# Order of the six leaf gathers, and the share of VectorE in the first tree's up products, in the last batch of a fused transformer block

## The edit

In the last batch, the three leaf numbers of q, k and v are cast by one instruction, after all three are picked, and the three up rows are gathered directly after it, followed by the down rows of q, k and v. Before, each tree had its own cast, and the order was up q, up k, down q, down k, up v, down v. All 16 up products of tree q are done by DVE (before: 9 by DVE, 7 by GpSimd), so GpSimd has no step up0 any more; its step up2 comes ahead of weigh0. DVE's first products of tree v come ahead of its last sum of tree k, as those of k came ahead of q's before.

```diff
-    ("Pool", "up1"): 59, ("Pool", "weigh0"): 61, ("Pool", "weigh1"): 62, ("Pool", "up2"): 63, ("Pool", "weigh2"): 66,
+    ("Pool", "up1"): 59, ("Pool", "weigh0"): 61, ("Pool", "weigh1"): 62, ("Pool", "up2"): 60, ("Pool", "weigh2"): 66,
...
     if b == B - 1:
-        return (7, 10, 0) if t < 3 else (8, 8, 4)
+        return ((0, 10, 0), (7, 10, 0), (7, 10, 0), (8, 8, 4))[t]
...
-                if t != 1:
+                if t in (0, 3):
                     first_product(t)
                 links[0] += 1
                 nc.vector.reduce_sum(hid_ps[:, t, n:LW], w[:, n:LW, :], axis=AXX).then_inc(S["dve_link"], 1)
-                if t == 0:
-                    first_product(1)
-                dve.wait_ge(S["up_ready"], 4 * b + t)
-                link(nc.vector.reduce_sum(hid_ps[:, t, 0:n], w[:, 0:n, :], axis=AXX))
+                if t < 2:
+                    first_product(t + 1)
+                if n:
+                    dve.wait_ge(S["up_ready"], 4 * b + t - 1)
+                    link(nc.vector.reduce_sum(hid_ps[:, t, 0:n], w[:, 0:n, :], axis=AXX))
...
+                elif k == "gather_up01" and last:
+                    pool.wait_ge(S["picked"], 4 * b + 3)
+                    nc.gpsimd.tensor_copy(idx[:, 0:3], chosen[:, 0:3]).then_inc(S["idx_ready"], 3)
+                    pool.wait_ge(S["idx_ready"], 4 * b + 3)
+                    for t in range(3):
+                        gather_up(b, t)
                 elif k == "gather_up01":
                     gather(b, 0)
                     gather(b, 1)
...
                 elif k == "gather_up2":
 
-                    gather(b, 2)
+                    if not last:
+                        gather(b, 2)
...
                 elif k[:2] == "up":
-                    if (b, k) != (B - 2, "up3"):
+                    if (b, k) not in ((B - 2, "up3"), (B - 1, "up0")):
                         up(b, int(k[2]))
```

## What the kernel has to compute

```python
def _fff(x, nw, nb, w1, b1, w2, b2, act):
    node = jnp.zeros(x.shape[:2], dtype=jnp.int32)
    for _ in range(DEPTH):                        # DEPTH = 8
        logit = jnp.einsum('bsd,bsd->bs', x, nw[node]) + nb[node]
        node = 2 * node + 1 + (logit > 0).astype(jnp.int32)
    leaf = node - NN                              # 0 .. 255
    h = act(jnp.einsum('bsd,bsdl->bsl', x, w1[leaf]) + b1[leaf])
    return jnp.einsum('bsl,bsld->bsd', h, w2[leaf]) + b2[leaf]

q = _fff(xn, q_...)   ; k = _fff(xn, k_...)   ; v = _fff(xn, v_...)    # relu
att = softmax(q @ k.T / sqrt(D))
y = xn + att @ v
return y + _fff(y, f_...)                                              # gelu
```

## Where the time went without the edit

| | before |
|---|---|
| median of 3 runs | 679.15 us (678.81 to 680.03) |
| the profiled execution, its own time | 679.74 us |
| the span of its trace | 677.5 us |
| PE busy | 608.1 us, 90% of the span |
| DVE busy | 450.5 us, 66% |
| ACT busy | 394.6 us, 58% |
| POOL busy | 280.4 us, 41% |
| chain that ended last | PE 65%, POOL 16%, DVE 7%, ACT 6%, issue 3%, DMA 2% |

### Profiler output for the unedited kernel

How to read it: one execution, slowest core, us unless ns; L and a number is a source line. 1 busy time by engine, 2 the same in 40 slices (tenths; PEclk the granted TensorE clock), 3 DMA queues, 4 the chain that set the end, 5 groups by cost and what they waited for, 6 DMA issues and landing times.

```text
span 677.5 us, 10771 instructions
## 1 busy us (share of the span) xinstructions
PE 608.1 (90%) x4122; PEld 536.2 (79%) x4122; DVE 450.5 (66%) x799; ACT 394.6 (58%) x837; POOL 280.4 (41%) x267
## 2 busy tenths in 40 slices
PE   5899999999999999898999999989999998865664
PEld 3688888999998989777988898777989897744554
DVE  1666656777776776776777777776778776842833
ACT  2765555677664555866556855957557755521541
POOL 3210002021110207996162438876161548944832
PEclk9999999999999999998999999999999999975795
DMA  9710000020100008130030045300300052103812
GB/s 200 218 33 1 1 0 1 1 63 32 32 1 1 1 2 320 31 99 1 1 129 1 1 147 239 118 13 1 126 4 1 5 222 99 66 1 128 352 51 119
DMA packets 21401, 48.52 MB, mean 72 GB/s; under 512 B 1508, under 2 KB 14696, under 8 KB 17256
## 3 DMA queue, kind: packets, MB, share of 16 engines
q0 software_dynamic: 4608, 34.74, 13.6%
q1 hardware_dynamic: 16024, 12.79, 7.1%
q10 hardware_dynamic: 720, 0.33, 0.2%
HBM read 47.59 MB, written 0.26 MB: 71 GB/s over the span
## 4 chain that ended last, share of the span: by engine, by line
PE 65%; POOL 16%; DVE 7%; ACT 6%; issue 3%; DMA 2%; ACTq 0%; POOLq 0%; DVEq 0%
PE ps_s L428 24%; PE ps_av L428 20%; PE ps_ring L648 13%; POOL leaf L1417 6%; PE ps_m L428 4%; PE ps_ring L428 3%; POOL leaf L1421 3%; ACT prob L977 2%; POOL leaf L1458 2%; DVE chunk_max L1268 2%; POOL ct_lo L1386 1%; DVE pt_lo L1062 1%; ACT pt_hi L905 1%; DMA leaf<-up_f_dram,idx 1%; POOL leaf L1399 1%
## 5 line engine op out<-in xcount | busy, mean ns | idle before, releaser
L905 ACT CAST pt_hi<-ps_ring 128x512 fp32r<-128x512 f32 x256 | 144.5, 590 | 149.5 <-PE ps_ring L648 147.3
L1062 DVE TENSOR_TENSOR pt_lo<-ps_ring,pt_hi 128x512 fp32r<-128x512 f32 x256 | 170.4, 686 | 63.2 <-ACT pt_hi L905 63.1
L648 PE MATMUL ps_ring<-ident,prob 128*128 128x128 f32 x1024 | 145.2, 274 | 14.5 <-DVE x_sb L1300 4.9
L977 ACT ACTIVATE prob<-ps_s,neg_max 128x1024 f32<-128x1024 f32 x128 | 141.7, 1113 | 27.4 <-DVE neg_max L1351 27.2
L1268 DVE TENSOR_REDUCE chunk_max<-ps_s 128x1 f32<-128x1024 f32 x128 | 150.7, 1216 | 4.5 <-PE ps_s L428 4.4
L428 PE MATMUL ps_av<-pt_hi,c_hi 128*128 128x256 f32 x512 | 151.3, 295 | 0.0
L648 PEld LDWEIGHTS ps_ring<-ident,prob 128*128 128x128 f32 x1024 | 117.2, 141 | 41.3 <-issue 23.6
L428 PE MATMUL ps_av<-pt_lo,c_hi 128*128 128x256 f32 x512 | 144.7, 283 | 0.0
L428 PE MATMUL ps_av<-pt_hi,c_lo 128*128 128x256 f32 x512 | 144.6, 282 | 0.0
L428 PE MATMUL ps_s<-ct_hi,q_hi 128*128 128x512 f32 x256 | 113.4, 443 | 5.1 <-ACT prob L977 3.5
L428 PE MATMUL ps_s<-ct_hi,q_lo 128*128 128x512 f32 x256 | 102.1, 399 | 0.0
(11 more groups left out here) (264 smaller groups left out, 747.5 us busy)
## 6 DMA issues: line engine op xcount, KB each, us to landing
stage<-ctx_t_dram SPq DMA_DIRECT2D x16, 256.0 KB, 3.4
stage<-ctx_rows_dram SPq DMA_DIRECT2D x16, 256.0 KB, 3.0
leaf<-w_v_dram SPq DMA_DIRECT2D x1, 512.0 KB, 8.1
leaf<-w_o_dram SPq DMA_DIRECT2D x1, 512.0 KB, 10.8
dec<-decay_dram SPq DMA_DIRECT2D x1, 512.0 KB
nw<-node_w_dram SPq DMA_DIRECT2D x1, 510.0 KB
wsm<-w_small_dram SPq DMA_DIRECT2D x1, 448.0 KB
leaf<-wq_t_dram SPq DMA_DIRECT2D x1, 384.0 KB, 11.3
```

The source lines that it names most:

```text
L648: last = nc.tensor.transpose(o[:, i * P:(i + 1) * P], prob[:, n % 2, k:k + P], ident[:])
L905: nc.scalar.copy(pt_hi[:, pp, row:row + KPC, P * (n % 2):P * (n % 2 + 1)], ps_ring[:, i % 2, :].rearrange("p (k q) -> p k q", k=KPC)).then ...
L977: nc.scalar.activation(prob[:, n % 2, 1024 * e:1024 * (e + 1)], ps_s[:, 1024 * e:1024 * (e + 1)], ACT.Exp, bias=neg_max[:, n:n + 1], accum ...
L1062: return nc.vector.tensor_tensor(o, a, b_, op)
```

## Timing with the edit

Run time went up by 0.94%.

The changed kernel takes 684.48 us (median of 4 runs, 683.44 to 685.63) against 678.98 us (675.89 to 680.03) on the same chip: a ratio of 1.0094, 95% interval 1.0063 to 1.0126. The profiled execution took 683.44 us with a span of 681.4 us. The shares of the engines hardly moved (PE 610.1 us, 90%; DVE 450.1 us; ACT 394.5 us; POOL 279.4 us). What moved lies in the end stretch.

The account below looks back on a forecast made before the run. q's and k's leaf sums on PE, behind queued gathers, set the end. q's sum 4.5 us later, perhaps half a microsecond back, some of 1.7 us idle price: 4.0 to 6.0 us more, 684.0 us (681.3 to 686.4).

Parts of the forecast that it names:

- the path from the gathers through q's sum to the end: End stretch: gathers share one queue, then PE adds q's and k's leaf sums, then attention, tree f and output follow.
- the half microsecond to be given back: Gather queue in the end stretch: gathers queued without gaps may give back half a microsecond.
- the price of the idle time: PE before q's sum: idle some 5 us; some of 1.7 us of slower matmuls may return.
- the end as a fixed chain: After q's and k's leaf sums: attention, tree f and the output follow in a fixed chain.
- The joint cast is held under VectorE's product: Cast behind the third pick: held by DVE's 2.29 us product, first gather starts at about 629.35 instead of 626.68 us.
- q's down rows move to fourth place: Gather order: q's down rows land at 643.7 us, PE begins q's sum at about 644.2 us, 4.5 us later.
- q's up products all go to VectorE: Tree q's hidden layer: ready at about 642 us, ahead of its down rows, so the move doesn't matter.
- the sum of 4.0 to 6.0 us: Whole kernel: the time added by later gathers and PE's idle time, less what gapless queueing gives back.
- The strongest way to the other side: Tree v: if its hidden layer held the chain, v would be ready up to 2 us sooner, at 677.2 us; faster 0.07.

Follow-up runs that it names:

- the six trial kernels: One-edit variants: kernel before with q's products all on DVE, or joint cast; changed kernel with cast on DVE, y from PSUM, 38 or 18 fillers; 678.24 to 684.81 us.
- the fillers: Changed kernel plus 18 identity matmuls with unused results in TensorE's idle time before q's sum; 682.98 us against 678.80 us before, ratio 1.0069.

## Looking back

### Why the prediction was right

The forecast was 684.0 us, and slower. Measured were 684.48 us, a ratio of 1.0094 (1.0063 to 1.0126). **The main cause is that q's down rows land later, because they are the fourth gather instead of the third and the gathers start later; TensorE then adds q's blocks at the lower clock, 0.50 instead of 1.00 in that stretch.** Counted from the third pick (the moment at which VectorE delivers the last of the three leaf numbers), ScalarE's first down block of q starts at 17.25 us instead of 12.50 (4.75 us later), and from there to the end of q's and k's sums it is 10.15 us instead of 8.41 (1.74 us more). Together 6.49 us. The attention, tree f and the output follow in 26.98 us instead of 27.57: tree f's last sum took 5.87 us in the one trace and 6.69 us in the other.

In the prediction's own terms the path from the gathers through q's sum to the end was right, and two terms were not: the half microsecond to be given back did not come, and the price of the idle time was taken at less than it was. The forecast of 4.85 us more (684.0 against 679.15) lies near the 5.50 us by which the medians differ, and 1.64 us below the 6.49 us of the sums. That it came so near is in part luck, for the prediction had the end as a fixed chain: the 0.59 us won there stand on the length of tree f's last sum, which took 5.26 to 6.29 us in the traces of the six trial kernels, and no run shows that the change shortens it.

1. *The joint cast is held under VectorE's product, and the first gather starts 2.7 us later.* Right in mechanism and size. The cast took 2.12 us and the first gather started 2.69 us later. With y, one of that product's two inputs, read from PSUM instead of SBUF, the cast took 0.19 us and the gather started 1.71 us earlier than in the changed kernel; the time stayed (684.81 against 684.48 us), so in this order of the gathers the hold costs nothing that the time shows. That not the cast alone is held shows with the cast moved to VectorE: then the issue of the first gather on GpSimd took 2.83 us instead of 1.06.

2. *q's down rows move to fourth place, and PE starts q's sum about 4.5 us later.* Right: the first block came 4.75 us later. This is the larger part. With the new order and no hold (y in PSUM) the sums of q and k ended 5.70 us late, and the kernel stayed 0.86% (0.61 to 1.11) above the one before. There q's down rows landed 4.0 us later than before (15.7 against 11.7 us after the pick): 0.98 us are the later first gather, which waits for the third pick (0.91 instead of -0.07 us), and 2.6 us the one more gather ahead (v's up rows, now third, landed at 13.0 us). q's blocks felt 3.24 us of it, as they had waited 0.8 us for q's hidden layer before.

3. *That q's up products all go to VectorE doesn't matter.* Right: alone in the kernel before, it gave a ratio of 0.9994 (0.9976 to 1.0013). q's hidden layer was ready 2.5 us ahead of its down rows in the changed kernel; 1.7 us were foreseen.

4. *Gathers queued without gaps may give back half a microsecond.* This step missed. q's down rows landed 17.16 us after the third pick. The fourth gather of before had landed at 641.05 us, 14.3 us after that pick; with the 2.7 us of later start this gives 17.0 us. Nothing came back.

5. *Some of the 1.7 us of slower matmuls after TensorE's idle time may return.* Right in mechanism, too small in size: the term was entered as a part of 1.7 us, and 1.74 us came. TensorE had been idle for 4.70 us and ran at 0.50. With that idle time filled by 18 matmuls the clock stayed at 1.00, and q's first block to the end of the sums took 8.40 us, as before, where the changed kernel takes 10.15. So the sum of 4.0 to 6.0 us fell short of the 6.49 us seen at the end of the sums. The price is not the same in every trace: with the cast moved to VectorE that stretch took 9.83 us, with y in PSUM 10.87 us.

6. *The strongest way to the other side: v's hidden layer holds the chain, and v is ready up to 2 us sooner.* It did not come about. v's up rows did land earlier (14.5 instead of 16.9 us after the third pick), but VectorE was busy for 7.79 of the 8 us from 638 to 646 us, and v's hidden layer was ready at 21.42 us instead of 21.07, no sooner; q's and k's sums were copied 6 us behind it.

The two steps that the change moves ahead, VectorE's first products of v and GpSimd's products of v, were not run alone. In the changed kernel's trace they don't lie on this path: GpSimd had been idle for 0.64 us when q's down rows landed, and TensorE worked without a pause from 642.01 us to the end of the sums.

What the prediction did not see is that its terms don't add. The joint cast by itself in the kernel before, with its hold and the old order, cost 3.83 us at the end of the sums and 0.60% (0.34 to 0.86) of the time; the new order with the joint cast but without the hold 5.70 us; all of it together 6.49 us. Taking the hold out of the changed kernel brought q's blocks forward by 1.51 us, and 0.72 us of that went into slower matmuls: 10.87 us from first block to copy instead of 10.15. In each of these traces q's sum ran in part or whole at the lower clock: either delay brings it about, and together they don't bring it twice (first block to copy took 1.48, 2.46 and 1.74 us more than before).

### What to carry to other kernels

Gathers on one queue land one after another, 2.6 to 3.4 us apart here for about 1 MB each, so their order is a schedule. Put each where its first user stands in line, and not all inputs of one kind ahead of those of the other, when the step that sets the end needs both kinds of the first tree. An instruction that waits for the last of three results can start just as the producer starts its next instruction, as the joint cast did here; look what that next one is, and whether it holds the engine that waits. A delay ahead of TensorE costs more than its length when the clock falls in it (here 1.74 us on top of 4.75), and taking back a part of it need not take back that price.

### What the runs showed of the hardware that was not expected

The hold reaches the issue of an indirect gather: 2.83 us when it began 0.37 us into a VectorE product with two SBUF inputs, 1.06 us under the same product with one of them in PSUM. But in the kernel before, the first gather began 0.07 us ahead of the product with two SBUF inputs and took 1.06 us under it. So in these traces what begins under the product is held, and what has begun ahead of it is not. The product itself took 2.28 us in one form and 2.29 us in the other, so moving y to PSUM cost VectorE nothing.

After 3.19 us without matmuls (y in PSUM) TensorE ran q's sum in 7.08 us, after 4.70 us (the changed kernel) in 6.36 us, and after 1.00 us with the fillers ahead of it in 4.61 us: the shorter of the two long pauses was followed by the slower sum. The granted clock from 642 to 646 us was 0.50 behind both long pauses and 1.00 with the fillers. Why the shorter pause was followed by the slower sum was not settled.
